# One stage in place of two in an audio tower: expert, delta-rule projections and chunk coefficients in a single rotating loop, with the gate's sums taken by matmuls

## What was changed

The two stages become one with nine turns and a first partial one. In turn i each engine does a part of the expert of batch i+1, of the projections of batch i and of the coefficients of batch i-1, all three interleaved in a fixed order in each engine's program. The loops are written out. The normalised input of the expert is made on ScalarE and kept for one batch instead of eight. The gate's sums are 48 matmuls (a tile of h as the stationary operand, its 125 reciprocal deviations as one moving column) and one matmul of ones with the shifts. The groups of key dots have three PSUM banks instead of six. Beta and the sigmoid are made per batch within the turn. The values are copied from PSUM by ScalarE instead of VectorE. The zeros come from the first coefficient tile, which GpSimd clears (it was ScalarE's work to clear the two tiles), and GpSimd waits for the stored zeros ahead of its part of the first turn. The squares are written into the tile of the normalised keys.

```diff
+def expert_projections_coefficients(nc, io, h, stats, mean, rstd, slots_dram, pairs_dram, k_all, q_all, v_all, k_rows_dram,
+                                    k_turned_dram, coef_dram, psum, ident, ones, block_sum):
...
+        zeros = out[0][:].rearrange("p c k -> p (c k)")[:, 0:max(per_part)]
...
+        DOTS = 3
...
+        def dots(n):
+            d, width, lo, hi = groups[n]
+            return psum[5 + n % DOTS][:, 0:(hi - lo) * width]
...
+        def iterations(body):
+            for i in range(-1, B + 1):
+                body(i + 1 if i + 1 < B else None, i if 0 <= i < B else None, i - 1 if i >= 1 else None)
...
+                def body(e, p, k):
+                    if p is not None:
+                        sp.wait_ge(s["kqn_ready"], p + 1)
...
+                        sp.wait_ge(s["k_stored"], 16 * (p + 1))
+                        sp.sem_inc(s["k_free"], 1)
+                        for w in range(4):
...
+                    if k is not None:
+                        sp.wait_ge(s["out_ready"], k + 1)
+                        sp.wait_ge(s["dots_free"], DOTS + NG * (k + 1))
+                        sp.dma_start(coef_dram[k], out[k % 2][:]).then_inc(s["stored"], 16)
+                        sp.wait_ge(s["stored"], 16 * (k + 1))
+                        sp.sem_inc(s["out_free"], 1)
+                iterations(body)
...
+                nc.gpsimd.memset(out[0][:], 0.0).then_inc(out_made, 1)
+                pool.wait_ge(out_made, 1)
+                for flat, n in zip(flats, per_part):
+                    for k in range(ZERO_PARTS):
+                        pool.dma_start(flat[k], zeros[:, 0:n]).then_inc(zeros_stored, 16)
+                nc.gpsimd.memset(out[1][:], 0.0).then_inc(out_made, 1)
+                pool.wait_ge(s["gates_kept"], 1)
...
+                def add_bias(b):
+                    pool.wait_ge(s["b_gated"], b + 1)
+                    pool.wait_ge(s["xg_ready"], NT * (b + 1))
...
+                def product(b, d):
+                    if d > 3:
+                        pool.wait_ge(s["dots_psum"], NG * b + LAST[d - 3] + 1)
+                    elif b > 0:
+                        pool.wait_ge(s["dots_psum"], NG * (b - 1) + LAST[ND + d - 3] + 1)
+                    width = C - d
+                    keys = k_all[:, b, :].rearrange("p (c t) -> p c t", t=C)
+                    nc.gpsimd.tensor_tensor(products[:, d % 3, 0:NCH * width].rearrange("p (c t) -> p c t", t=width),
+                                            keys[:, :, d:C], keys[:, :, 0:width], ALU.mult).then_inc(s["products_ready"], 1)
+                def body(e, p, k):
+                    if e is not None:
+                        add_bias(e)
+                    if k is not None:
+                        for d in range(4, C):
+                            product(k, d)
+                    if e is not None and e + 1 < B:
+                        weigh(e + 1)
+                    if p is not None:
+                        add_later_bias(p)
+                        pool.wait_ge(s["k_taken"], 2 * (p + 1))
+                        for d in range(1, 4):
+                            product(p, d)
+                weigh(0)
+                pool.wait_ge(zeros_stored, 2 * 16 * ZERO_PARTS)
+                pool.wait_ge(out_made, 2)
+                pool.sem_inc(s["zeroed"], 1)
+                pool.wait_ge(s["bias_ready"], 1)
+                iterations(body)
...
+                for b in range(B):
+                    for t in range(NT):
+                        col = b * NT + t
+                        mm = nc.tensor.matmul(psum[7][:, b:b + 1], h[0:TT, col, :], rstd[0:TT, col:col + 1],
+                                              start=(t == 0), stop=(t == NT - 1))
+                pe.wait_ge(s["shifted"], 1)
+                nc.tensor.matmul(psum[6][:, 0:NTILES], ones[0:TT, :], shift[0:TT, :], start=True, stop=True
+                                 ).then_inc(s["sums_psum"], 1)
...
+                def key_dots(b, lo, hi):
+                    for n in range(lo, hi):
+                        d, width, first, last = groups[n]
+                        if first == 0:
+                            pe.wait_ge(s["products_ready"], ND * b + d)
+                        pe.wait_ge(s["dots_free"], NG * b + n + 1)
+                        nc.tensor.matmul(dots(n), block_sum[:], products[:, d % 3, first * width:last * width],
+                                         start=True, stop=True).then_inc(s["dots_psum"], 1)
...
+                def body(e, p, k):
+                    if p is not None:
+                        pe.wait_ge(s["xnT_ready"], 2 * (p + 1))
...
+                            mm = nc.tensor.matmul(psum[t // 2][0:TT, (t % 2) * 2 * D:(t % 2 + 1) * 2 * D],
+                                                  xnT[:, t * TT:(t + 1) * TT], w_kq[:], start=True, stop=True)
+                        mm.then_inc(s["kq_psum"], 1)
+                    if k is not None:
+                        key_dots(k, 0, 3)
+                    if e is not None:
+                        pe.wait_ge(s["xg_ready"], NT * (e + 1))
+                        if e >= 2:
+                            pe.wait_ge(s["q_taken"], 2 * (e - 1))
+                        elif e == 1:
+                            pe.wait_ge(s["y_taken"], 1)
+                        turned(3, xg, "xgT_psum")
+                    if k is not None:
+                        key_dots(k, 3, 5)
+                    if e is not None:
+                        pe.wait_ge(s["xgT_ready"], 2 * (e + 1))
+                        pe.wait_ge(s["w_gated"], e + 1)
+                        for t in range(NT):
+                            mm = nc.tensor.matmul(psum[3 + t // 3][0:TT, (t % 3) * D:(t % 3 + 1) * D],
+                                                  xgT[:, t * TT:(t + 1) * TT], w_sel[:, e, :], start=True, stop=True)
+                        mm.then_inc(s["y_psum"], 1)
+                    if k is not None:
+                        key_dots(k, 5, 7)
+                    if p is not None:
+                        if e is not None:
+                            pe.wait_ge(s["y_taken"], e + 1)
+                        else:
+                            pe.wait_ge(s["q_taken"], 2 * p)
+                        for half, (lo, hi) in enumerate(HALVES):
+                            mm = nc.tensor.matmul(psum[3 + half][:, 0:hi - lo], w_v[:], xnT[:, lo:hi], start=True, stop=True)
+                        mm.then_inc(s["v_psum"], 1)
+                    if k is not None:
+                        key_dots(k, 7, 10)
+                    if p is not None:
+                        pe.wait_ge(s["kqn_ready"], p + 1)
+                        pe.wait_ge(s["v_taken"], 2 * (p + 1))
+                        turned(3, kqn[:, :, 0:D], "k_psum")
+                        for half, (lo, hi) in enumerate(HALVES):
+                            nc.tensor.matmul(psum[half][:, 0:hi - lo], w_b[:], xnT[:, lo:hi], start=True, stop=True
+                                             ).then_inc(s["b_psum"], 1)
+                        pe.wait_ge(s["k_taken"], 2 * (p + 1))
+                        turned(3, kqn[:, :, D:2 * D], "q_psum")
+                    if k is not None:
+                        key_dots(k, 10, 12)
+                    if e is not None:
+                        pe.wait_ge(s["xn_ready"], NT * (e + 1))
+                        if p is not None:
+                            pe.wait_ge(s["b_taken"], 2 * (p + 1))
+                        turned(0, xn, "xnT_psum")
+                iterations(body)
...
+                def cross(b, lo, hi):
+                    if lo == 0:
+                        act.wait_ge(s["zeroed"], 1)
+                        act.wait_ge(s["out_free"], b + 1)
+                    for n in range(lo, hi):
+                        d, width, first, last = groups[n]
+                        if n < NEG:
+                            act.wait_ge(s["neg_ready"], 2 * (NEG * b + n + 1))
+                        else:
+                            act.wait_ge(s["dots_psum"], NG * b + n + 1)
+                        s0, s1 = max(0, SUB - d), min(SUB, C - d)
+                        at = SUB * SUB + (s0 + d - SUB) * SUB + s0
+                        nc.scalar.activation(out[b % 2][:, first:last, at:at + (s1 - s0 - 1) * (SUB + 1) + 1:SUB + 1],
+                                             dots(n).rearrange("p (c t) -> p c t", t=width)[:, :, s0:s1],
+                                             ACT.Identity, scale=-1.0).then_inc(s["dots_free"], 1)
+                def body(e, p, k):
+                    if e is not None:
+                        if e > 0:
+                            act.wait_ge(s["xgT_psum"], e)
+                        normalized(e, xg, "xg_ready")
+                    if p is not None:
+                        act.wait_ge(s["kq_psum"], p + 1)
+                        act.wait_ge(s["k_free"], p + 1)
+                        act.wait_ge(s["q_psum"], p)
+                        for j in range(3):
```

(157 more changed lines are left out.)

418 lines of the change are left out of this document (89 added, 329 removed).

## What the kernel has to compute

```python
# expert of block 0: one of 16 experts per batch, chosen by the mean over positions
scores = softmax(mean(layernorm(h), axis=1) @ Wg + bg); idx = argmax(scores); gate = scores[idx]
h = h + gate[:, None, None] * (layernorm(h) @ We[idx] + be[idx][:, None, :])
# delta rule of block 1, on x = layernorm(h), 8 heads of 16
q, k, v = heads(x @ Wq), heads(x @ Wk), heads(x @ Wv); beta = sigmoid(heads(x @ Wb))
q = q / norm(q); k = k / norm(k)
for t in range(L):
    S = S + outer(k[t], beta[t] * (v[t] - k[t] @ S)); o[t] = q[t] @ S
```

## Where the time went without the edit

| | us |
|---|---|
| median of 3 runs | 1816.1 (1810.4 to 1817.6) |
| profiled execution | 1810.8 |
| its span | 1809.0 |
| TensorE busy, whole span | 1289.1 (71%) |
| VectorE busy, whole span | 997.0 (55%) |
| ScalarE busy, whole span | 999.4 (55%) |
| GpSimd busy, whole span | 442.3 (24%) |
| first stage at hand | 605.6 to 783.2 |
| second stage at hand | 783.2 to 938.4 |
| mean granted TensorE clock | 0.748 of full speed |

### Profiler output for the unedited kernel

How to read it: one execution, slowest core, us unless ns; L and a number is a source line. 1 busy time by engine, 2 the same in 40 slices (tenths; PEclk the granted TensorE clock), 3 DMA queues, 4 the chain that set the end, 5 groups by cost and what they waited for, 6 DMA issues and landing times. The chain is left out here.

```text
span 1809.0 us, 52677 instructions
## 1 busy us (share of the span) xinstructions
PE 1289.1 (71%) x16296; PEld 866.2 (48%) x16296; DVE 997.0 (55%) x4300; ACT 999.4 (55%) x2764; POOL 442.3 (24%) x535
## 2 busy tenths in 40 slices
PE   7655399999999447745545666666888731999990
PEld 4343134444444335522324555555566521999990
DVE  1378423333333556658867999996677750333333
ACT  1143399999999324563225777775323211777770
POOL 0013200000000151136521111111054562455550
PEclk9866599999999658877765555555655555999995
DMA  3012523333331540144442322331011115766647
GB/s 81 5 51 89 122 47 50 47 48 48 47 48 25 216 134 24 29 76 191 175 188 72 90 85 86 90 92 29 3 31 29 34 36 185 227 211 206 207 127 209
DMA packets 151670, 171.38 MB, mean 95 GB/s; under 512 B 44295, under 2 KB 128413, under 8 KB 149662
## 3 DMA queue, kind: packets, MB, share of 16 engines
q1 hardware_dynamic: 131846, 137.56, 28.4%
q0 software_dynamic: 13504, 26.54, 4.6%
q10 hardware_dynamic: 6232, 6.14, 1.2%
HBM read 105.26 MB, written 69.60 MB: 97 GB/s over the span
## 5 line engine op out<-in xcount | busy, mean ns | idle before, releaser
L653 ACT ACTIVATE att_e<-tower_banks,att_guard 125x750 f32<-125x750 f32 x384 | 337.1, 882 | 29.4 <-PE tower_banks L568 22.4
L568 PE MATMUL tower_banks<-att_piece_b,att_piece_a 96*125 96x375 bf16 x768 | 207.1, 353 | 19.4 <-issue 7.4
L1485 PE MATMUL tower_banks<-delta_u_rows,delta_k_rows 26*32 26x64 f32 x2400 | 130.9, 305 | 89.2 <-DVE delta_u_rows L1609 82.3
L582 PE MATMUL tower_banks<-att_e,att_values 125*32 125x375 f32 x1536 | 161.8, 493 | 0.0
L2197 POOL DMA_INDIRECT result_rows<-experts_y,experts_index x128 | 127.9, 999 | 134.3 <-DVE experts_y L2320 110.6
L568 PEld LDWEIGHTS tower_banks<-att_piece_b,att_piece_a 96*125 96x125 bf16 x768 | 75.3, 136 | 176.5 <-ACT att_e L653 167.7
L1729 POOL DMA_INDIRECT slot_rows<-finish_rows,finish_slot_in x96 | 114.5, 1193 | 140.3 <-ACT finish_rows L1946 109.4
L1535 ACT ACTIVATE delta_state<-tower_banks,delta_masks 128x32 f32<-128x32 f32 x596 | 138.9, 284 | 15.0
L1475 PE MATMUL tower_banks<-delta_keys,delta_state 32*32 32x10 f32 x4800 | 126.6, 205 | 14.6 <-issue 12.1
L2275 ACT ACTIVATE experts_inner<-tower_banks,routing_b 128x240 f32<-128x240 f32 x256 | 104.8, 462 | 47.4 <-PE tower_banks L2230 47.3
L2230 PE MATMUL tower_banks<-experts_xT,experts_w_chunks 128*128 128x240 f32 x512 | 117.8, 374 | 14.6 <-issue 13.9
(11 more groups left out here) (273 smaller groups left out, 2630.9 us busy)
## 6 DMA issues: line engine op xcount, KB each, us to landing
routing_w<-moe_w SPq DMA_DIRECT2D x128, 256.0 KB
chunk_coefficients<-coef_out SPq DMA_DIRECT2D x8, 2812.5 KB, 8.3
delta_coef<-chunk_coefficients SPq DMA_DIRECT2D x25, 900.0 KB
head_pieces<-heads_pieces SPq DMA_DIRECT2D x8, 1125.0 KB, 5.0
att_piece_a<-head_pieces SPq DMA_DIRECT2D x96, 93.8 KB
att_piece_b<-head_pieces SPq DMA_DIRECT2D x96, 93.8 KB
slot_rows<-mix_zeros POOLq DMA_DIRECT2D x6, 1290.0 KB, 12.4
experts_x<-slot_rows SPq DMA_DIRECT2D x64, 120.9 KB
```

What stands on the lines that cost most here:

```text
L568: mm = nc.tensor.matmul(psum[2 * (q % 2) + half][0:TT, 0:HALF], piece_a[:, g, q, j * TT:(j + 1) * TT], piece_b[:, g, q, half * HALF:(half ...
L582: mm = nc.tensor.matmul(psum[4 + half][32 * q:32 * q + 32, 0:HALF], values[0:TT, s % EBUFS, q, :, :].rearrange("p a f -> p (a f)"), e[0:TT ...
L653: nc.scalar.activation(e[0:TT, s % EBUFS, q, :].rearrange("p (a t) -> p a t", a=2), psum_banks[0:TT, 2 * (q % 2):2 * (q % 2) + 2, 0:HALF], ...
L1485: mm = nc.tensor.matmul(state_bank(q)[32 * w:32 * w + 32, :], k_rows[rows, half, u, q, :], u_rows[rows, u, q, 0:64], start=False, stop=Fal ...
```

## A guess before measuring

No engine is full, so the fixed order within a turn was taken to set the pace. Head +1.5 and rest -18 gave -16.5 us, about 1800 from 1816.1; range 1774 to 1826.

## Measured

Faster: a run takes 1.6% less time than it did.

The changed kernel takes 1781.3 us (median of 4 runs, 1778.1 to 1782.3) against 1813.3 us for the kernel before in the same comparison; the ratio is 0.9838 with a 95% interval of 0.9818 to 0.9858. The forecast was 1800 us.

A forecast was written before the change was run, and what follows sets the result against it.

The forecast's parts named there:

- The head of the stage: Start of the joined stage: no gain expected, zero stores and GpSimd's wait hold it; 54.9 plus 1.5 us.
- the matmul sums: In the head: they replace about 23 us of normalising and copying, but no gain expected.
- A joined turn: Repeated loop: fixed order sets the pace, about 31.5 us against 31.8 together; six turns 189 us.
- ScalarE's busy share: Per batch in the loop: 7.5 + 5.5 = 13.0 us, plus about 7 us for normalising, two copies and two table switches.
- The two table loads: ScalarE within a turn: two table switches of 1.28 us, counted in its added work of about 7 us.
- The first turn: First full turn of the joined loop, without coefficients: 24 us.
- the last two without an expert: End of the joined loop, two turns without an expert: about 38 us.
- the store: End of the stage, store and barrier from 929.2 to 938.4 us: another 9 us.
- The sum: Whole kernel: 1.5 - 18 = -16.5 us, about 1800 from 1816.1.
- the second term: Rest of the stage behind the head: 260 us against 277.9, entered in the sum as -18.
- The case of a 35 us turn: Joined loop: more waits than counted, six turns add 21 us, about 1822; chance of slower by over 0.5% 0.22.

## Review

### Why the prediction had the direction right and the size wrong

**The main cause.** Most of the gain comes from the ends of the two stages, and the largest part whose cause is shown is a row of sigmoids and clears at the boundary between them. The two stages together went from 332.8 to 302.8 us. Of the 30 us, 21.9 were saved at the ends (the last projection turn, the boundary with the first coefficient batch, and the last batch with its store), 8.6 in the repeated work, and the head gave 0.5 back. At the ends, the kernel before spent 33.4 us from the boundary to the end of the first coefficient batch, where a later batch takes 16.8; these 33.4 us held a row of sigmoids and clears on ScalarE of 17 us. With that row alone spread out in the old kernel, the time fell by 12.7 us (ratio 0.9932, interval 0.9915 to 0.9948), of which the trace gives 10.7 us to the boundary. The rest of the 21.9 us lies in the last projection turn, the barrier and the filling of the second stage, which the joined loop has once and not twice; that these are the cause is argued and not shown, since none was changed by itself.

**Why the repeated work gained so little.** Two large effects nearly cancel. The coefficients of a batch cost 16.8 us in their own stage and 3.0 us in a joined turn: with them left out, a turn took 25.5 us, with them 28.5. But the projection turn itself grew from 14.9 to about 25.5 us. The new order puts the whole chain of the next batch into one turn, and TensorE also ran slower: its granted clock in the projection turns was 0.86 before, 0.72 with the coefficients left out and 0.80 in the joined turns, and the key and query projections of one batch took 4.9 us on average in the joined turns against 3.2 before. How the growth divides between order and clock was not separated. In six turns 14.9 + 16.8 = 31.7 us became 28.5, which saves 19.6 us; the first turn, with no coefficients to fill it, went from 14.9 to 25.9 and gave 11.0 back. With the interleaving undone and the new order kept, the kernel took 1878.2 us, 97 more: the new order pays only because there is something to fill its gaps with.

**What the prediction said, step by step.**

- The head of the stage would gain nothing from the matmul sums, since the zero stores and the new wait on them hold it, and would grow by 1.5 us. Right: it grew by 0.5 us (54.0 to 54.5). Taking the sums over a third of the tiles freed TensorE for 13.7 us and gained nothing. Moving the wait behind the second turn's bias additions brought the first addition forward by 5.5 us and made the two stages 4.8 us shorter. One part of the reason was off: I took the matmul sums to replace about 23 us of work, a saving that is then lost. They saved nothing to begin with. The 96 passes took 20.6 us with the granted clock at 0.50, and from the start of the first tile or matmul to the last sum it was about 22 us in both kernels.
- A joined turn would take 31.5 us, practically the 31.8 of the two parts, with the fixed order and ScalarE's chain as its pace. The chain of operations is the one in the trace, and the size is wrong: this is the step that failed. A full turn takes 170.9/6 = 28.5 us, and over six turns the 3.0 us are 18. The term that was mis-sized is the coefficients' share. I put the first turn, which has no coefficients, at 24 us and a full one at 31.5, which leaves 7.5 us for the coefficients. With the coefficients left out a turn took 25.5 us, so they cost 3.0 us, and the rest of the turn was put 1.5 us too low. More of the coefficient work ran in idle times of the turn than I had counted; which of the waits I counted did not arise stays open. ScalarE's busy share was put at 13.0 + 7 = 20 us and measured 109.6/6 = 18.3 us. The forecast also didn't reckon with a lower granted clock than in the rows it used; that worked the other way.
- The two table loads of 1.28 us in a turn would stand on the path. Right in kind: with a plain copy in place of the sigmoid, and so without the loads, the seven turns took 26.5 us each and not 28.1, 1.6 us less where the two loads take 2.56. TensorE's clock rose with it, from 0.80 to 0.87 in the full turns, and VectorE became 90% busy, so the 1.6 us are not the loads' own time alone. The Trainium skill's page "ScalarE: Activation LUTs", section "What ACT_TABLE_LOAD costs", gives about 1283 ns for a load; the trace shows 1.28 us for each. The section counts about 2.66 us for a whole switch, with a drain; in the turn from 802.32 us on the sigmoid begins 1.32 us after the last operation ahead of the load has ended.
- The first turn would take 24 us, the last two without an expert 38 and the store 9. Measured: 24.9 from the first projection, and 51.6 for the last two and the store, 4.6 more than forecast. Where the 4.6 us arose is not shown. One part may be VectorE beside GpSimd: its last five multiplications for a batch took 2.98 us in the last batch, with GpSimd idle, and 5.5 us in the batch before.
- The sum: 1.5 - 18 us was forecast, 0.5 - 30.5 measured. The 12.5 us that the second term lacks are -18 from the turns, +4.6 from the tail and +0.9 from the first turn. That what is saved would be mostly filling, tail, clears and sigmoids between the stages was right: the ends gave 21.9 of the 30 us. The repeated work was not expected to save anything, and it gave the other 8.6. (The case of a 35 us turn adds up to 1821 us and not 1822.)

**The strongest rival that the traces dismiss.** VectorE and GpSimd slow each other down, and the joined loop spreads their work. But VectorE's three costliest groups on the inverses took 92.3 us before (33.3 + 32.6 + 26.4) and take 94.2 after (32.9 + 31.9 + 29.4). GpSimd's products fell from 78.7 to 72.5 us, while its two additions rose from 28.9 to 35.4. So nothing was gained there. Nor did a higher clock help: TensorE was busy for 134.5 us in the repeated work before and for 142.3 after. One rival stays untested: the change also writes the loops out, which in the coefficient stage came with 0.3 us less per batch, and what that gives in the projection turns was not measured.

### What to carry to other kernels

Before joining two stages, measure separately what stands in a row at their boundary: in this kernel spreading it alone gave 12.7 of about 30 us. When work is interleaved into a loop whose engines all have idle time, ask not what the added work costs but how long the loop's own dependent chain becomes in the new order; here the added work cost 3.0 of its 16.8 us, and the turn without it grew from 14.9 to 25.5 us. Look at TensorE's granted clock in both orders as well. A buffer that is lent out as the source of a large transfer ties whoever first waits for it: put that wait where the buffer is first written.

### What the hardware showed beyond what I expected

VectorE and GpSimd were slower when both worked on SBUF tiles at once. The same five multiplications of the inverses took, in the timeline of after, 5.50 us in the last batch but one, with GpSimd at work on products in the first 3.5 us, and 2.98 us in the last batch, with GpSimd idle:

```profile
881.47 5.50 DVE L1253 TENSOR_TENSOR fused_out<-fused_inv,fused_beta 128x150 f32<-128x150 f32 x5
...
898.82 2.98 DVE L1253 TENSOR_TENSOR fused_out<-fused_inv,fused_beta 128x150 f32<-128x150 f32 x5
```

In the kernel before they also took 2.98 us in the last batch, with GpSimd idle. In the kernel without the sigmoid they took up to 7.14 us. GpSimd pays too: its later bias addition took 1.81 us before and 1.80 us with the coefficients left out, where VectorE has no inverses to make, and 18.7/8 = 2.34 us after. The Trainium skill's page "SBUF — State Buffer", section "SBUF: two separate sides", says that one pair of ports is shared by these two engines and held by one for a whole instruction, an operation of VectorE with two SBUF inputs included; these traces agree with that, and none of the runs tested the rule itself.

Matmuls with a single moving column are not cheap: 96 passes over a 125x128 stationary tile took 20.61 us, 215 ns each, at a granted clock of 0.50, and TensorE's weight loads were busy for as long.
